# A four-layer graph network kernel on eight cores: held loads, per-graph statistics counts, the first norm on GpSimd, new engine orders, and part of the Laplacian on ScalarE

### What does this kernel compute?

```python
def _L0_gnn_ref(x, adj, weight, bias):
    adj_norm = adj / (jnp.sum(adj, axis=-1, keepdims=True) + 1e-8)
    h_neigh = jnp.einsum('bnm,bmf->bnf', adj_norm, x)
    return jax.nn.relu(jnp.concatenate([x, h_neigh], axis=-1) @ weight + bias)

def _L1_gnn_ref(x, adj, mask, weight, w_ih, w_hh, b_ih, b_hh):
    A = (adj != 0).astype(x.dtype)
    h = x
    for l in range(5):
        agg = jnp.einsum('bij,bid->bjd', A, h @ weight[l])
        h = _gru_cell(agg, h, w_ih, w_hh, b_ih, b_hh)
    return h * mask[..., None]

def _L2_gnn_ref(x, adj, gamma, beta, W_self, W_neigh):
    xn = layernorm(x) * gamma + beta
    s_out, s_in = rsqrt(adj.sum(axis=1)), rsqrt(adj.sum(axis=2))    # 0 where the sum is 0
    L = eye - s_out[:, :, None] * adj * s_in[:, None, :]
    return jax.nn.softplus(xn @ W_self + jnp.einsum('bij,bjf->bif', L, xn) @ W_neigh)

def _L3_gnn_ref(x, adj, eps, W1, b1, W2, b2):
    h = (1.0 + eps) * x + jnp.einsum('bnm,bmd->bnd', adj, x)
    return jax.nn.relu(h @ W1 + b1) @ W2 + b2
```

### Which lines change?

The loads are held: behind the first group's x, every load waits until 18 constant matmuls have run, and the order of the loads is new. All x come ahead of the adjacency, and the late weights are issued behind the first state transposes. The first norm moves from ScalarE to GpSimd: `normal0` subtracts the mean and multiplies by the root, and its ReLU moves into the copy that follows the transpose. Statistics (sums, moments, clip, the end of the second layer) signal once for each graph, where they signalled once for each group or piece. `variance`, `invert_rows` and the steps of `scales` become calls with places of their own. In many calls the wait that is expected last is now placed last. The Laplacian of the first two groups is scaled on ScalarE, one call for each graph, straight from PSUM; the last two stay on VectorE. The PSUM banks and the order of the calls on every engine are new, and the constant matmuls go from 251 to 118. The diff is cut; the orders on VectorE, ScalarE and GpSimd and the middle of the order on TensorE are left out.

```diff
+LAP_ON_ACT = 2
...
+        def lapT_end(g):
+
+            return (lapT_scaled, g + 1) if g < LAP_ON_ACT else (lapT_done, g - LAP_ON_ACT + 1)
...
+            def pace_loads():
+
+                sp.wait_ge(first_fillers, 1)
...
-            load_x(0); load_fold(); load_hh(); load_columns(); load_l0(); load_adjT(0); load_x(1); load_adj(0); load_adjT(1); load_x(2); load_adj(1); load_adjT(2); load_adj(2); load_x(3); load_adjT(3); load_adj(3); load_late()
-            turn_high(2); turn_low(2); turn_high(4); turn_low(4); turn_high(5); turn_low(5); turn_high(7); turn_low(7)
-            turn_low(8); turn_high(8); turn_high(9); turn_low(9); turn_high(10); turn_low(10); turn_high(11); turn_low(11)
-            turn_high(12); turn_low(12); turn_high(13); turn_low(13); turn_high(14); turn_low(14); turn_high(15)
-            turn_low(15); turn_high(16); turn_low(16); turn_high(17); turn_low(17); turn_high(18); turn_low(18)
-            turn_high(19); turn_low(19)
+            load_x(0); pace_loads(); load_fold(); load_hh(); load_x(1); load_adjT(0); load_l0(); load_columns(); load_x(2)
+            load_adjT(1); load_x(3); load_adjT(2); load_adj(0); load_adj(1); load_adjT(3); load_adj(2); load_adj(3)
+            turn_high(2); turn_low(2); load_late(); turn_high(4); turn_low(4); turn_high(5); turn_low(5); turn_high(7)
...
             def root0(g):
-                root(norm0, GROUPS, g)
+                part = GROUPS[g]
+                if g == 0:
+                    pool.wait_ge(half_set, 1)
+                pool.wait_ge(norm0.var_ready, g + 1)
+                nc.gpsimd.tensor_tensor(at(norm0.rstd, part), at(norm0.var, part), at(minus_half, part), ALU.pow)\
+                  .then_inc(norm0.rstd_ready, 1)
+
+            def normal0(g):
+                pool.wait_ge(norm0.rstd_ready, g + 1)
+                for b in GROUPS[g]:
+                    last = nc.gpsimd.tensor_scalar(of(rows, b), of(x, b), norm0.mv[:, b, 0:1], norm0.rstd[:, b:b + 1],
+                                                   ALU.subtract, ALU.mult)
+                last.then_inc(norm0.rows_ready, 1)
...
             def raw(n, part):
                 for b in part:
-                    last = nc.vector.bn_stats(n.stats[:, b, :], of(x, b))
-                last.then_inc(n.stats_done, 1)
+                    nc.vector.bn_stats(n.stats[:, b, :], of(x, b)).then_inc(n.stats_done, 1)
 
             def moments(n, parts, g):
-                dve.wait_ge(n.stats_done, g + 1)
                 for b in parts[g]:
-                    last = nc.vector.bn_aggr(n.mv[:, b, :], n.stats[:, b, :])
-                last.then_inc(n.moments_done, 1)
+                    dve.wait_ge(n.stats_done, b + 1)
+                    nc.vector.bn_aggr(n.mv[:, b, :], n.stats[:, b, :]).then_inc(n.moments_done, 1)
 
             def variance(n, parts, g, squared_scale):
-                dve.wait_ge(n.moments_done, g + 1)
-                nc.vector.tensor_scalar(at(n.minus_mean, parts[g]), at(n.mv, parts[g])[:, :, 0], -1.0, None, ALU.mult)
+                dve.wait_ge(n.moments_done, parts[g][-1] + 1)
+                if n is not norm0:
+                    nc.vector.tensor_scalar(at(n.minus_mean, parts[g]), at(n.mv, parts[g])[:, :, 0], -1.0, None, ALU.mult)
                 nc.vector.tensor_scalar(at(n.var, parts[g]), at(n.mv, parts[g])[:, :, 1], LN_EPS, 1.0 / squared_scale,
                                         ALU.add, ALU.mult).then_inc(n.var_ready, 1)
...
             def gather(g):
-                dve.wait_ge(l0_summed, g + 1)
                 dve.wait_ge(l0_biased, g + 1)
                 dve.wait_ge(row_inv_done, g + 1)
+                dve.wait_ge(l0_summed, g + 1)
...
             def leave(p):
                 ps = bank_of["out_turn"][PIECE_GROUP[p]]
-                dve.wait_ge(out_turned, PIECE_GROUP[p] + 1)
                 if p == 0:
                     dve.wait_ge(mask_ready, 1)
+                dve.wait_ge(out_turned, PIECE_GROUP[p] + 1)
                 for b in PIECES[p]:
-                    last = nc.vector.scalar_tensor_tensor(of(x, b), seat(ps, b), mask_s[:, b:b + 1], of(x, b),
-                                                          ALU.mult, ALU.add)
-                last.then_inc(x2_done, 1)
+                    nc.vector.scalar_tensor_tensor(of(x, b), seat(ps, b), mask_s[:, b:b + 1], of(x, b),
+                                                   ALU.mult, ALU.add).then_inc(x2_done, 1)
...
             def statistics2(p):
-                dve.wait_ge(x2_done, p + 1)
-                raw(norm2, PIECES[p])
+                for b in PIECES[p]:
+                    dve.wait_ge(x2_done, b + 1)
+                    nc.vector.bn_stats(norm2.stats[:, b, :], of(x, b)).then_inc(norm2.stats_done, 1)
                 moments(norm2, PIECES, p)
 
             def clip(p):
-                dve.wait_ge(norm2.moments_done, p + 1)
                 for b in PIECES[p]:
-                    last = nc.vector.tensor_scalar(of(rows, b), of(x, b), norm2.mv[:, b, 0:1], 0.0, ALU.subtract, ALU.max)
-                last.then_inc(clipped, 1)
+                    dve.wait_ge(norm2.moments_done, b + 1)
+                    nc.vector.tensor_scalar(of(rows, b), of(x, b), norm2.mv[:, b, 0:1], 0.0, ALU.subtract, ALU.max)\
+                      .then_inc(clipped, 1)
...
-                nc.scalar.activation(across(rowsT, GROUPS[g]), bank_of["l0_turn"][g][:], ACT.Copy).then_inc(l0_rowsT_done, 1)
+                nc.scalar.activation(across(rowsT, GROUPS[g]), bank_of["l0_turn"][g][:], ACT.Relu).then_inc(l0_rowsT_done, 1)
...
+            def turned_lapT(g):
+                if g == 0:
+                    act.wait_ge(w_lo_done, LAYERS + 1)
+                act.wait_ge(lap_turned, g + 1)
+                for b in GROUPS[g]:
+                    last = nc.scalar.activation(of(lapT, b), seat(bank_of["lap_turn"][g], b), ACT.Copy, scale=sums[:, b:b + 1])
+                last.then_inc(lapT_scaled, 1)
...
-            first_table(); normal0(0); l0_rowsT(0); l0_own(0); l0_neigh(0); split_high(0); normal0(1); split_high(1)
...
+            l0_rowsT(0); first_table(); l0_own(0); l0_neigh(0); l0_rowsT(1); split_high(0); split_high(1); split_high(2)
...
+            def start_fillers():
+                warm("T", 18).then_inc(first_fillers, 1)
...
-            warm("T", 136); l0_turn(0); row_of_extremes(); warm("Q", 17); spread_peak(); add_rows(0); l0_products(0)
-            l0_owns(0); fold(0); warm("Z", 7); l0_sum(0); warm("J", 22); l0_turn(1); add_rows(1); l0_products(1); l0_owns(1)
-            l0_turn(2); l0_sum(1); l0_products(2); l0_owns(2); l0_turn(3); add_rows(2); fold(1); add_rows(3); transposes(0)
...
-            state_r(19); state_z(19); message_z(19); message_r(19); state_h(19); warm("I", 7); l2_turn(1); out_turn(2)
-            warm("Q", 8); l2_products(1); message_n(19); l2_sum(1); mix(0); lap_turn(3); warm("I", 19); hide0(0)
-            out_turn(3); hide1(0); l2_turn(2); warm("Q", 14); l2_products(2); project(0); l2_sum(2); l2_turn(3); mix(1)
-            l2_products(3); warm("Q", 12); l2_turn(4); l2_sum(3); l2_products(4); hide0(1); hide1(1); l2_sum(4); mix(2)
-            project(1); mix(3); hide1(2); hide0(2); mix(4); hide0(3); hide1(3); project(2); hide0(4); hide1(4); project(3)
-            project(4)
+            start_fillers(); warm("T", 74); fold(0); warm("T", 14); row_of_extremes(); fold(1); l0_turn(0); add_rows(0)
+            l0_owns(0); spread_peak(); l0_products(0); l0_turn(1); l0_sum(0); l0_owns(1); add_rows(1); add_rows(2)
+            l0_turn(2); l0_products(1); l0_products(2); l0_sum(1); l0_owns(2); add_rows(3); l0_turn(3); transposes(0)
+            fold(2); l0_products(3); l0_owns(3); l0_sum(2); aggregate(0); transposes(1); state_r(0); state_h(0)
...
+            message_n(19); lap_turn(2); l2_products(1); lap_turn(3); mix(0); l2_sum(1); hide0(0); hide1(0); out_turn(3)
+            l2_turn(2); warm("H", 12); l2_products(2); project(0); l2_sum(2); l2_turn(3); mix(1); l2_products(3)
+            l2_turn(4); l2_sum(3); l2_products(4); hide1(1); hide0(1); l2_sum(4); mix(2); project(1); hide1(2); mix(3)
+            hide0(2); mix(4); hide0(3); hide1(3); hide0(4); hide1(4); project(2); project(3); project(4)
```

More of the change, by code:

```diff
@@ L43 @@
 PIECE_GROUP = [piece[0] // GB for piece in PIECES]
+LAP_ON_ACT = 2
 LAST_PIECE = [max(p for p, group in enumerate(PIECE_GROUP) if group == g) for g in range(NG)]
[L47 to L62, removed]
+BANK_OF = dict(l0_turn="H T Q I".split(),
+               l0_products="Q H I R".split(),
+               l0_owns="T R R J".split(),
+               l0_sum="Z H Z T".split(),
+               message_n="I X T X T I J I X J T J T J T T J R J J".split(),
+               out_turn="I X R R".split(),
+               lap_turn="H X T Z".split(),
+               l2_turn="T I X R I".split(),
+               l2_products="T Q Q J T".split(),
+               l2_sum="Q Q I Z I".split(),
+               mix="R X X R T".split(),
+               hide0="I T X R H".split(),
```

(105 more changed lines are left out.)

161 lines of the change are left out of this document (57 added, 104 removed).

### What does the profiler show before the change?

One profiled execution on the slowest core, in us unless ns is written; L12 is line 12 of the kernel. 1 busy time (PEld: TensorE's weight loads), 2 busy tenths in 40 slices (PEclk: granted clock), 3 DMA queues, 4 the chain that ended last, 5 costly groups with the idle time before them and its releaser, 6 DMA issues.

```text
span 176.2 us, 3616 instructions; the slowest of 8 cores (171.1 to 176.2 us)
## 1 busy us (share of the span) xinstructions
PE 166.6 (95%) x1250; PEld 116.7 (66%) x1250; DVE 139.4 (79%) x424; ACT 122.1 (69%) x219; POOL 100.7 (57%) x107
## 2 busy tenths in 40 slices
PE   7999996999989999999999999997999999999993
PEld 7988985985544545544545545543664689999993
DVE  0637579949998977997769769999899999995632
ACT  2053949478959998587777767539977979679540
POOL 1203538528994597958588597254574925427500
PEclk9999997599999999999999999999999999999999
DMA  4989820000021312114441714030211000010003
GB/s 87 219 97 321 240 77 0 0 4 2 10 49 29 61 37 60 35 29 98 50 89 30 91 32 89 0 61 4 60 30 32 4 0 2 4 60 0 36 27 119
DMA packets 20593, 10.01 MB, mean 57 GB/s; under 512 B 17888, under 2 KB 18400, under 8 KB 20576
## 3 DMA queue, kind: packets, MB, share of 16 engines
q1 hardware_dynamic: 20576, 9.78, 25.6%
HBM read 4.54 MB, written 1.05 MB: 32 GB/s over the span
## 4 chain that ended last, share of the span: by engine, by line
PE 49%; DVE 20%; ACT 11%; SPq 7%; DMA 6%; issue 5%; POOL 1%; DVEq 0%
DMA x<-x_in 6%; DVE rgate L461 3%; PE ps_R L844 3%; PE ps_R L846 3%; PE ps_R L845 3%; ACT rows L618 3%; PE ps_Z L844 3%; PE ps_Z L846 2%; PE ps_Z L845 2%; DVE state L480 2%; PE ps_Z L766 2%; PE ps_T L766 2%; SPq L212 2%; SPq L215 2%; DVE agg_lo L455 2%
## 5 line engine op out<-in xcount | busy, mean ns | idle before, releaser
L269 POOL TENSOR_TENSOR norm_rstd<-norm_var,minus_half 128x4 f32<-128x4 f32 (+1 forms) x18 | 17.9, 993 | 36.9 <-DVE norm_var L357 22.9
L300 POOL TENSOR_TENSOR kept<-zgate,state 128x512 f32<-128x512 f32 x20 | 26.0, 1298 | 11.1 <-ACT zgate L681 11.1
L295 POOL TENSOR_TENSOR state_lo<-state,state_hi 128x512 f16<-128x512 f32 x20 | 23.3, 1167 | 11.6 <-ACT state_hi L666 9.8
L618 ACT ACTIVATE rows<-x,norm_shift,norm_rstd 128x128 f32<-128x128 f32 x48 | 19.8, 482 | 10.3 <-POOL norm_shift L272 10.2
L345 DVE BATCH_NORM_STATS2 norm_stats<-x 128x6 f32<-128x128 f32 x64 | 14.1, 280 | 9.4 <-DMA x<-x_in 9.1
L675 ACT ACTIVATE rgate<-ps_R,brz,gscale 128x512 f32<-128x512 f32 x20 | 15.5, 773 | 5.1 <-PE ps_R L846 4.8
L461 DVE SCALAR_TENSOR_TENSOR rgate<-ps_H,bhn,rgate 128x512 f32<-128x512 f32 x20 | 14.9, 744 | 4.3 <-ACT rgate L675 3.3
L681 ACT ACTIVATE zgate<-ps_Z,brz,gscale 128x512 f32<-128x512 f32 x20 | 15.4, 772 | 2.6 <-PE ps_Z L846 2.5
L670 ACT ACTIVATE agg_hi<-ps_Q 128x512 f16<-128x512 f32 x20 | 11.9, 593 | 6.2 <-PE ps_Q L865 6.1
L455 DVE TENSOR_TENSOR agg_lo<-ps_Q,agg_hi 128x512 f16<-128x512 f32 x20 | 13.7, 685 | 1.1 <-ACT agg_hi L670 0.9
L864 PE MATMUL ps_Q<-pattern,node_hi 128*128 128x128 f16 x80 | 11.1, 219 | 0.4 <-issue 0.2
(11 more groups left out here) (299 smaller groups left out, 493.1 us busy)
## 6 DMA issues: line engine op xcount, KB each, us to landing
x<-x_in SPq DMA_DIRECT2D x4, 256.0 KB, 9.8
adjT<-adjT_in SPq DMA_DIRECT2D x4, 256.0 KB, 10.1
adj<-adj_in SPq DMA_DIRECT2D x4, 256.0 KB, 10.5
out<-hid SPq DMA_DIRECT2D x3, 256.0 KB, 2.5
fold_pack<-fold_in SPq DMA_DIRECT2D x1, 512.0 KB, 6.4
late_pack<-late_in SPq DMA_DIRECT2D x1, 448.0 KB, 10.1
node_hi<-state_hi SPq DMA_TRANSPOSE x16, 2.4
node_lo<-state_lo SPq DMA_TRANSPOSE x16, 2.5
```

The costliest lines, as they stand in the source:

```text
L269: nc.gpsimd.tensor_tensor(at(n.rstd, part), at(n.var, part), at(minus_half, part), ALU.pow)\
L295: nc.gpsimd.tensor_tensor(state_lo[g][:], state[g][:], state_hi[g][:], ALU.subtract).then_inc(state_ready, 1)
L300: nc.gpsimd.tensor_tensor(kept[g][:], zgate[g][:], state[g][:], ALU.mult).then_inc(kept_done, 1)
L618: last = nc.scalar.activation(of(rows, b), of(x, b), ACT.Relu, bias=n.shift[:, b:b + 1], scale=n.rstd[:, b:b + 1])
```

### What were the times without the change?

| | |
|---|---|
| device time, median of 3 runs | 175.24 us (174.01 to 175.28) |
| span of the profiled execution, slowest core (core 0) | 176.2 us |
| span of the other seven cores in that execution | 171.1 to 173.2 us |
| PE busy | 166.6 us (95%) |
| DVE busy | 139.4 us (79%) |
| ACT busy | 122.1 us (69%) |
| POOL busy | 100.7 us (57%) |

### What did the forecast say?

The in-order TensorE stream, busy for 95% of the span, was taken as the bound, hanging on the arrival of x in the first 40 us. 175.2 - 3 - 1.7 - 0.5 = 170.0 us; stated 170.2 us, between 166.5 and 174.5 us.

### What happened to the run time?

Change in run time: +3.2%.

The changed kernel takes 180.08 us, the median of four runs (179.35 to 181.10), against 174.74 us for the kernel before beside it. The ratio is 1.032, with a 95% interval of 1.026 to 1.038: slower by 3.2%.

A forecast was written before the change was run, and what follows sets the result against it.

The forecast's parts named there:

- The constant matmuls at the start still hold the first transpose until about 10 to 11 us: Start of TensorE: 106 constant matmuls and two folds precede the first transpose, so the earlier first x buys little by itself.
- The last x lands 4 to 5 us earlier, because four transfers fewer stand ahead of it: Loads: the last group's x has four 256 KB transfers fewer ahead, so it was estimated to land 4 to 5 us earlier.
- The wait at 28 us goes, and a dip of the clock with it, minus 3 us: Core 0, first layer: TensorE's 1.90 us idle before 28.07 us and, most likely, the lower clock after it go: minus 3 us.
- 55 constant matmuls leave the stream between the calls of the first layer, minus 1.5 to 2 us net: TensorE before the second layer's first step: about 3.5 us of fillers leave, part returning as waits, above all on GpSimd's queue.
- The Laplacian on ScalarE and the new signals, minus 0.5 us; the middle and the end as before: Two 0.68 us scalings leave VectorE, ScalarE gets eight short calls, signals cost something: minus 0.5 us; middle unchanged, end about 0.
- The strongest way to the other side: low clock, GpSimd's norm, 178 us: Fewer constant matmuls bring idle and a lower clock, GpSimd's norm delays the first layer: 178 us; slower by over 1%, chance 0.10.

### Why was the prediction wrong?

The forecast was 170.2 us, faster by 3%; the kernel took 180.08 us, 3.2% slower than before.

**The main cause is that VectorE sets the tile of the constant matmuls behind the statistics of the first x.** The new order on VectorE does this, and it makes two things late. TensorE's stream begins with constant matmuls of that tile: it starts at 5.2 us instead of 1.06, and its first transpose at 14.5 to 15.7 us instead of 10.8 to 12.4. And the loads behind the first x are held until 18 of these matmuls have run: the second load is issued at 7.3 us instead of 1.2. The first recurrent step, behind the first layer, then starts at 37.6 to 42.3 us instead of 31.0 to 32.3. Setting the constants first in the changed kernel, and nothing else, took the time from 180.08 to 174.92 us (ratio to the kernel before 1.032 to 1.001). Putting the hold and the late constants into the kernel before made it slower by 3.1% (2.1% to 4.2%). Without any hold, and with the constants first, the ratio is 1.004 (1.000 to 1.008), so a hold that starts with the constants set first is neither gain nor loss within what is measured.

How the loss divides between the late loads and the late start of TensorE is not shown, as no run has one without the other; the traces show both at work. On the slowest core of the changed kernel the chain of waits goes over a load: the second x is asked for at 8.16 us and used at 16.93 us, and GpSimd's norm follows. In the kernel before with the hold and the late constants, TensorE waits for no load over 0.4 us on the six cores at full clock, and its first recurrent step comes as long after its first constant matmul (28.8 to 30.8 us) as without them (29.9 to 31.2 us), so there the late start of TensorE is the whole delay.

**The second cause is the first norm on GpSimd.** Four subtract-and-multiply calls on 128 x 128 take it 3.13 us a group, against 1.65 us on ScalarE, and they stand in one queue with the roots and the bias. Putting the norm back on ScalarE alone took 3.3 us off (176.78 us, ratio 1.011). With the norm on ScalarE and the constants first the kernel takes 172.55 us, 1.3% less than before (ratio 0.987, 0.978 to 0.995).

Step by step:

- *The constant matmuls at the start still hold the first transpose until about 10 to 11 us.* Missed; this is the step that failed first. It started at 14.5 to 15.7 us, because those matmuls began at 5.2 us. The prediction took them to start at 1.06 us, as in the trace of before. The full diff had it all: a wait of SyncE for `first_fillers`, a wait of TensorE for `filler_set`, and a list for VectorE that begins with `statistics0(0); constants()`. With the constants set first the transpose starts at 10.4 to 12.0 us, about where the prediction had it.
- *The last x lands 4 to 5 us earlier, because four transfers fewer stand ahead of it.* Missed, for the same reason: the order of the queue was read and its start was not. The last x landed at 19.3 to 21.6 us, where before it landed at 17.0 to 21.2 us on seven cores and at 23.0 us on the slowest. VectorE came to it at 20.2 to 22.2 us and waited for it on no core. With the constants first it landed at 14.0 to 18.1 us, in the middle 2.6 us earlier than before.
- *The wait at 28 us goes, and a dip of the clock with it, minus 3 us.* Missed twice. The dip on the slowest core was a feature of the one profiled execution: of 26 other executions of the kernel before, 20 have every core at a mean clock of 0.995 or more, with slowest cores at 171.7 to 174.2 us and times of 173.5 to 176.0 us. The 175.2 us from which the 3 us were taken lies among these times, so most likely they were not in it. And the changed kernel has the low clock on every core (0.971 to 0.990), with waits for GpSimd's norm of 1.6 to 2.2 us on every core between 26 and 37 us.
- *55 constant matmuls leave the stream between the calls of the first layer, minus 1.5 to 2 us net.* Missed. About as much as the 3.5 us that they had filled came back as waits: on the slowest core 2.28 us for adjT and 2.18 us for GpSimd's norm. GpSimd was named as the likely place and given no price of its own; its norm costs 3.3 us in the changed kernel, by the run that puts it back, and 2.4 us once the constants are first.
- *The Laplacian on ScalarE and the new signals, minus 0.5 us; the middle and the end as before.* Not tested by themselves. From the first recurrent step to the end the changed kernel needs 135.9 us where before needed 141.0, by two cores that ended their first layer at the full clock. Part of it is accounting: one fold of weights (0.65 us) and two calls of the first layer (1.79 us until the step that follows them) now run ahead of that step. Behind it stand 48 fewer constant matmuls. Which of these and of the orders gives what is left open.
- *The strongest way to the other side: low clock, GpSimd's norm, 178 us.* This is nearest to what came, and the norm is confirmed. But it has nothing of the late start, the larger cause, so that its 178 us lie near 180.08 is in part luck. The low clock is there and does not carry the loss: with 72 more constant matmuls in the waits of the changed kernel more cores kept the full clock and the time was 181.06 us (ratio 1.038, 1.028 to 1.049), and the kernel before with the hold and the late constants lost 3.1% with most cores at 1.000. What the clock costs by itself is open.

The Trainium skill bears on two of these. "GPSIMD Engine Reference", section 4.1 Engine selection, advises VectorE for elementwise work, with GpSimd about twice as slow on two-input operations and near line rate on one input. Here GpSimd's call in the first norm, a subtract-and-multiply, has one tensor input and two values per partition: 794 ns on GpSimd for 128 x 128, 482 ns for ScalarE's norm of the same shape and 280 ns for a subtract-and-max of the same shape on VectorE, so GpSimd is 2.8 times as slow as VectorE on one tensor input and the measurement decides. "TensorE: Matmul & The Clock Gate", Part 1, says that the low rate is the default and that activity releases it. The traces agree on the second half: core 2 of the changed kernel stands idle for 2.28 us, shows 0.50 of full speed (1.2 GHz) from 20 to 25 us, and is back at 1.00 (2.4 GHz) from 30 to 35 us, after it had worked through.

### What carries over to other kernels?

When a load is made to wait, follow the semaphore back through every engine to an instruction that waits for nothing; here the road from "18 constant matmuls" led over a memset to the statistics of the first x, the very data whose traffic was being cleared. Then ask what else hangs on the same instruction: here it was the start of TensorE itself. A run that moves such an instruction shows its cost and not by which way it comes; that takes a run with one of the ways alone. Read the start of each engine's new order, not only the places that the change names. And before a dip of the clock on one core is priced as a gain, see whether other cores and other executions show it: a profile is one execution.

### What was not expected of the hardware?

- The first x, alone in the queues, is used 3.8 us after the start, against 6.1 to 7.7 us with the other loads issued right behind it. It gains the whole kernel nothing measurable: with the constants first the ratio is 1.001 with the hold and 1.004 without it.
- GpSimd needs 794 ns for a subtract-and-multiply on 128 x 128 and 1.16 us for a subtraction of two tensors on 128 x 512. Four calls, one for each graph, take 3.13 us. No run shows the same norm in one call, so what the cut into four costs is open.
- 72 constant matmuls in the waits of the changed kernel brought the clock back to 0.995 or more on 13 of 24 cores (2 of 24 without them) and no time with it. The matmuls added are work too, so what the low clock costs by itself is open.
